# A causal mask preset by ScalarE, and expert outputs accumulated by the DMA

## The chip, the cores and the metric

The kernel runs on one core of a Trainium2 chip. The metric is the device time of one execution in microseconds (us), the median of several runs. Engines are called as the profile calls them: PE (TensorE, matmuls), DVE (VectorE), ACT (ScalarE), POOL (GpSimd, which also issues indirect DMAs) and SP (SyncE, which issues plain DMAs). Each engine works through its own queue in order; between engines there are semaphores only.

## What is computed

One block of a gated cross-attention network, for 16 sequences of 56 tokens (896 tokens) of 256 values.

```python
x = x + tanh(g_xattn) * xattn(layernorm(x), ctx)       # 16 heads of 16; causal
x = x + tanh(g_ffn) * (moe(layernorm(x)) + shared(layernorm(x)))

# xattn
scores = where(causal, q @ k.T / 4, lowest)            # 56 x 56 for each sequence and head
out = softmax(scores) @ v;  return out @ Wout.T
# moe: 32 experts, each token sends itself to 4 of them, an expert keeps its first 64
y = w2[e] (silu(w1[e] x) * (w3[e] x))                  # 128 hidden
return sum over a token's kept experts of weight * y   # a token that found no room adds nothing
# shared: silu(x Wg) * (x Wu) @ Wd, 256 hidden
```

## The kernel before

The order of the work is written out by hand for each engine, and so are all semaphores. There is no planner.

**Attention.** Eight tiles of two sequences each (128 rows, 64 a sequence, 56 used). The scores of all 16 heads of a tile lie in two PSUM banks of 128x448. PE first writes the causal mask into each bank by a matmul of the identity with a bf16 mask tile (`scores`, L623) and then adds sixteen score matmuls to it (L625 to L631). DVE takes the row maxima and subtracts them (`softmax_shift`, L1214), one half of the heads after the other, out of the banks into SBUF; its last subtraction raises `probs_raw`, which frees the banks for the next tile and starts ACT's exponential (`exp_scores`, L1018). PE transposes the probabilities (`transpose_probs`), ACT copies them out (`copy_pT`), PE multiplies them with the values, transposes and projects. PE's loop over tiles works in this order: transposes of tile i-1, projection of tile i-2, scores of tile i+1. In the first tiles ACT's queue also holds table loads (L1044, L1048); in tiles 5 to 7 it holds the second normalisation (`normalise_x1`, `guess_rstd`), and PE's loop the transposes and logits of the router (`transpose_h2`, `logits`), which wait for ACT's copies (`copy_h2T`).

**Routing.** DVE picks the experts of each token, PE counts positions, and a table says for each slot of an expert (64 slots) which token and which of the token's four choices it holds (`entry`).

**Experts.** Sixteen pairs of experts. POOL gathers the 128 token rows of a pair from HBM by an indirect DMA (`gather`, L486). PE transposes them and multiplies (`gate_up`), ACT and DVE do the activation (`silu`, L1097, and `times_up`, L1443), PE multiplies again (`down`), ACT weighs the result with the slot weight (`weigh`). DVE works out slot weights for groups of three pairs, once all three gathers have landed (`slot_weights`, L1423; the last group is pairs 13 to 15). Results go back to token order in two ways:
- The first nine pairs (`NSENT`) are sent: POOL writes each slot's row of 256 values into `parts` in HBM, four planes of 896 rows, one for each choice of a token (`send`, L494). No two rows go to the same place, so sends don't wait for each other. `parts` is zeroed at the start of the kernel by SP (L361), ahead of the expert weights in the same queue.
- The other seven are combined on PE by matmuls with a one-hot matrix (`combine`, L897), which DVE builds (`slot_tokens`), fourteen a pair.

POOL's order is nine gathers (`AHEAD`), then send 0, gather 9, send 1, gather 10 and so on to gather 15 behind send 6, then sends 7 and 8 (L508 to L513). When all sends have landed, SP loads `parts` back in four loads (L396); DVE adds the four planes of each in two instructions (`add_parts`, L1461), in rounds `ADD_AT` of its own loop over pairs, and at the end adds the sum to PE's accumulators (L1487), which SP and ACT store.

Of the kernel before, what the change touches and what calls it, by code (L numbers as in the profile page):

```python
# [40 lines left out]
F = 128  # L41
# [29 lines left out]
def flamingo_block(nc, x, ctx, g_xattn, g_ffn, wq, wkv, wout, gate_w, gate_bias, w1, w2, w3,  # L71
                   sh_gate, sh_up, sh_down, out):
    stack = ExitStack()
    with stack:
# [87 lines left out]
        partrow = sb("partrow", [P, NPAIR], I32)  # L162

        NPARTE = TOPK * H * NC // (HC * 2 * F)
        parts_sb = sbv(sbv(w13_sb[:, 0:NPARTE], "p e c g f -> p (e c g f)"), "p (t k n) -> p t k n", k=TOPK, n=H)

# [62 lines left out]
        parts = nc.dram_tensor("parts", (TOPK * NTOK, H), F32).ap()  # L229
# [28 lines left out]
        eoh_ready, pos_done, placed = sem("eoh_ready"), sem("pos_done"), sem("placed")  # L258
        ev_ready, split_ready, exp_read = sem("ev_ready"), sem("split_ready"), sem("exp_read")
# [9 lines left out]
        ADD_AT = [NPAIR - 2, NPAIR - 1, NPAIR, NPAIR + 1]  # L269
# [3 lines left out]
        NCONST = 25  # L273
# [73 lines left out]
        def _(sp):  # L347
# [13 lines left out]
            sp.dma_start(parts.rearrange("(i p) c -> p i c", p=P), zero_rows[:, :, 0:H].to_broadcast([P, TOPK * NC, H])).then_inc(parts_zeroed, 16)  # L361
# [32 lines left out]
            parts_v = parts.rearrange("(t p k) c -> p t k c", p=P, k=TOPK)  # L394
# [8 lines left out]
        def _(pool):  # L403
# [47 lines left out]
            const(pool.tensor_scalar(noexp[:, :], valid[:, :], -NO_EXPERT, NO_EXPERT, ALU.mult, ALU.add))  # L451
            assert made[0] == NCONST - 1, made[0]
# [41 lines left out]
            def send(i):  # L494

                if i == 0:
                    pool.wait_ge(parts_zeroed, 16)
                    pool.wait_ge(partrow_ready, 1)
                pool.wait_ge(ob_copied, i + 1)
                pool.indirect_dma_start(  # L500
                    out=parts, out_offset=bass.IndirectOffsetOnAxis(ap=partrow[:, i:i + 1], axis=0),
                    in_=obw[:, i % NOB, :], in_offset=None, bounds_check=TOPK * NTOK - 1, oob_is_err=False,
                ).then_inc(part_sent[i % NOB], 16)
# [13 lines left out]
        def _(pe):  # L517
# [93 lines left out]
            def scores(t):  # L611
                if t == 0:
                    wait_banks(pe, S_BANK, S_BANK + 1)
                    wait_job(pe, "q", 0, 0)
                    wait_job(pe, "q", 0, 1)
                    pe.wait_ge(zero_tile, 2)
                else:
                    pe.wait_ge(probs_raw, t)
                if t == NT // 2:
                    wait_job(pe, "q", 1, 0)  # L620
                    wait_job(pe, "q", 1, 1)
                pe.wait_ge(kblk_ready, HC * (t + 1))
                for r in range(P // ROWS):  # L623
                    mm(bank[S_BANK + r][:, 0:HPC * S], ident_bf[:, :], causal[:, :, :].rearrange("p h k -> p (h k)"), True, False)
                for c in range(HC):  # L625
                    for r in range(P // ROWS):
                        part = slice(r * ROWS, (r + 1) * ROWS)
                        for b in range(2):
                            q0 = t * TT + b * S
                            last = mm(bank[S_BANK + r][b * BP:(b + 1) * BP, c * HPR * S:(c + 1) * HPR * S], qT[part, c, q0:q0 + BP],  # L630
                                      kblk[part, t % 2, c, b * HPR * S:(b + 1) * HPR * S], False, c == HC - 1)  # L631
                last.then_inc(scores_done, 1)
# [291 lines left out]
        def _(act):  # L924
# [92 lines left out]

            def exp_scores(t):  # L1018
                act.wait_ge(probs_raw, t + 1)
                nc.scalar.activation(probs[:, t % 2, :, 0:S], probs[:, t % 2, :, 0:S], ACT.Exp, scale=SCALE).then_inc(probs_ready, 1)  # L1020
# [110 lines left out]
        def _(dve):  # L1131
# [82 lines left out]
            def softmax_shift(t, routing):  # L1214
# [12 lines left out]
                for c in range(HC):  # L1227
                    ins = nc.vector.tensor_tensor(probs[:, t % 2, c * HPC:(c + 1) * HPC, 0:S], heads[c],  # L1228
                                                  rowmax[:, c * HPC:(c + 1) * HPC].unsqueeze(2).to_broadcast([P, HPC, S]), ALU.subtract)
                    if c == HC - 1:  # L1230
                        ins.then_inc(probs_raw, 1)
                    turn(routing)
# [179 lines left out]
            with nc.allow_low_precision(reason="sums of two whole numbers below 4096"):  # L1412
# [5 lines left out]
            nc.vector.scalar_tensor_tensor(out=partrow[:, :], in0=empty[:, :], scalar=-float(TOPK), in1=entryf[:, :],  # L1418
                                           op0=ALU.add, op1=ALU.add).then_inc(partrow_ready, 1)
            dve.wait_ge(tokens_ready, 1)  # L1420
            nc.vector.tensor_copy(tokenf[:, :], token[:, :]).then_inc(partrow_ready, 1)
# [11 lines left out]
            def slot_tokens(i):  # L1433

                if i == NSENT:
                    dve.wait_ge(iota_ready, 1)
                    dve.wait_ge(partrow_ready, 2)
# [23 lines left out]
            def add_parts(n):  # L1461

                t0, t1 = PARTS[n]
                p4 = parts_sb[:, t0:t1]
                dve.wait_ge(parts_in[n], 16)
                link(nc.vector.tensor_tensor(p4[:, :, 0:2], p4[:, :, 0:2], p4[:, :, 2:4], ALU.add))  # L1466
                link(nc.vector.tensor_tensor(p4[:, :, 0], p4[:, :, 0], p4[:, :, 1], ALU.add))  # L1467
# [45 lines left out]
```

## Time and profile before

| | |
|---|---|
| median of 3 runs | 155.04 us (155.03 to 155.06) |
| profiled execution | 154.76 us |
| its span | 153.0 us |
| granted PE clock, mean | 0.997 |
| PE busy | 135.6 us, 89% |
| DVE busy | 102.2 us, 67% |
| ACT busy | 66.4 us, 43% |
| POOL busy | 57.2 us, 37% |

The span is what the trace covers; the profiled execution's own time is 1.76 us longer. A busy share is an average over the whole span; no engine's share says what bounds a stage. The times in the trace are counted from the start of the span.

### The profile page before, as it was taken

To read this page: it belongs to the slowest core of one execution; us is meant where nothing else is said; L and a number is where in the kernel's file an instruction comes from. 1 tells how busy PE (TensorE), PEld (TensorE's weight loads), DVE (VectorE), ACT (ScalarE), POOL (GpSimd) and SP (SyncE) were. 2 spreads that over 40 slices of the span, in tenths; PEclk is the share of its full clock that TensorE was granted. 3 is DMA by queue.
4 is the path that set the end of the run, shared out by engine and by line. 5 is a ranking of instruction groups with operands and counts; after the bars stand their busy time and mean duration, and the time that the engine had idled before them with its cause. 6 is when DMAs were issued, how large, how long until landed. Compare 5 with 4: busy or idle time off the path is not lost.

```text
span 153.0 us, 3529 instructions
## 1 busy us (share of the span) xinstructions
PE 135.6 (89%) x1267; PEld 89.9 (59%) x1267; DVE 102.2 (67%) x345; ACT 66.4 (43%) x147; POOL 57.2 (37%) x86
## 2 busy tenths in 40 slices
PE   5778999999999888887889998889999999999980
PEld 5765555666677566664554575644444446666770
DVE  0089959877788988996899998122322327489971
ACT  0429868673464693624571412133534442221200
POOL 7976704442144000024100071777787774000000
PEclk9999999999999999999999999999999999999998
DMA  4999999999999999960466000244333222896007
GB/s 107 193 245 385 386 349 298 298 311 313 311 242 318 317 308 299 345 233 3 120 181 183 4 0 4 71 110 106 105 93 90 78 66 77 283 417 265 0 2 240
DMA packets 36151, 29.65 MB, mean 194 GB/s; under 512 B 4534, under 2 KB 34522, under 8 KB 36134
## 3 DMA queue, kind: packets, MB, share of 16 engines
q1 hardware_dynamic: 32664, 25.50, 56.1%
q0 software_dynamic: 1200, 3.00, 7.2%
q10 hardware_dynamic: 2270, 0.93, 2.6%
q8 instruction: 10, 0.16, 0.4%
q14 instruction: 7, 0.06, 0.1%
HBM read 22.14 MB, written 7.63 MB: 195 GB/s over the span
## 4 chain that ended last, share of the span: by engine, by line
DVE 28%; PE 27%; issue 15%; POOL 10%; DMA 10%; ACT 4%; SPq 2%; POOLq 1%; DVEq 0%; ACTq 0%
PE bank L519 23%; POOL slot_room L488 7%; DMA x_sb<-in_x 5%; PE bank L522 4%; DMA w_sb<-parts 3%; POOL parts L500 3%; DVE w_sb L1466 3%; ACT pT_room L933 2%; DVE w_sb L1467 2%; DMA parts<-kT,partrow 2%; DVE best L1286 2%; DVE onehot L1440 2%; DVE rowmax L1221 1%; DVE score L1280 1%; DVE probs_room L1487 1%
## 5 line engine op out<-in xcount | busy, mean ns | idle before, releaser
L462 POOL TENSOR_TENSOR kroom<-kT,rowmask 128x448 f32<-128x448 f32 x16 | 14.6, 933 | 16.1 <-PE bank L519 15.0
L488 POOL DMA_INDIRECT slot_room<-token_rows,token x16 | 16.4, 1025 | 8.7 <-issue 4.3
L1445 DVE TENSOR_TENSOR ctxT_room<-ctxT_room,bank 128x128 f32<-128x128 f32 x16 | 4.6, 288 | 20.3 <-ACT ctxT_room L1101 20.2
L519 PE MATMUL bank<-w_sb,kroom 128*64 128x256 f32 x128 | 17.4, 391 | 0.7 <-ACT kroom L933 0.4
L519 PE MATMUL bank<-hT,kT 128*128 128x448 f32 x32 | 13.1, 547 | 0.0
L519 PE MATMUL bank<-ob_hi,onehot 128*128 128x256 f32 x49 | 12.7, 296 | 0.3 <-DVE onehot L1440 0.3
L933 ACT ACTIVATE pT_room<-bank 128x512 f32<-128x512 f32 x16 | 8.7, 593 | 8.0 <-PE bank L522 7.9
L519 PE MATMUL bank<-ob_lo,onehot 128*128 128x256 f32 x49 | 12.0, 282 | 0.0
L1221 DVE TENSOR_REDUCE rowmax<-bank 128x8 f32<-128x448 f32 x16 | 9.4, 619 | 3.7 <-PE bank L519 3.7
L483 POOL TENSOR_TENSOR kroom<-eoh,entry_split 128x256 bf16<-128x256 bf16 x8 | 5.2, 674 | 17.5 <-DVE eoh L1310 14.7
L522 PE MATMUL bank<-ident,probs_room 128*128 128x128 f32 x80 | 11.0, 278 | 0.7 <-DVE kT L315 0.7
L519 PEld LDWEIGHTS bank<-w_sb,kroom 128*64 128x64 f32 x128 | 7.9, 136 | 5.6 <-issue 3.3
L519 PEld LDWEIGHTS bank<-ob_hi,onehot 128*128 128x128 f32 x49 | 9.3, 190 | 2.7 <-issue 2.7
L522 PEld LDWEIGHTS bank<-ident,probs_room 128*128 128x128 f32 x80 | 8.8, 141 | 3.5 <-issue 2.4
L519 PE MATMUL bank<-slot_room,pT_room 128*64 128x34 f32 x256 | 9.0, 225 | 1.8 <-ACT pT_room L933 1.8
L519 PE MATMUL bank<-w_sb,ctxT_room 128*64 128x256 f32 x64 | 10.4, 404 | 0.1
L500 POOL DMA_INDIRECT parts<-kT,partrow x9 | 9.3, 1038 | 2.9 <-issue 2.9
L519 PEld LDWEIGHTS bank<-slot_room,pT_room 128*64 128x64 f32 x256 | 8.3, 138 | 3.4 <-issue 3.4
L933 ACT ACTIVATE kroom<-bank 128x256 f32<-128x256 f32 (+1 forms) x17 | 6.6, 390 | 8.3 <-PE bank L522 8.2
L1101 ACT ACTIVATE ctxT_room<-bank 128x128 f32<-128x128 f32 x16 | 4.4, 277 | 12.8 <-PE bank L519 12.8
L519 PE MATMUL bank<-woutT,attn_room 128*128 128x256 f32 x32 | 8.9, 401 | 0.6 <-ACT attn_room L933 0.6
L1228 DVE TENSOR_TENSOR probs_room<-bank,rowmax 128x448 f32<-128x448 f32 x16 | 9.2, 618 | 0.2
(160 smaller groups left out, 278.0 us busy)
## 6 DMA issues: line engine op xcount, KB each, us to landing
w_sb<-in_L_ffn_w SPq DMA_DIRECT2D x32, 256.0 KB, 5.2
w_sb<-in_L_ffn_w SPq DMA_DIRECT2D x8, 512.0 KB, 6.5
parts<-rows SPq DMA_DIRECT2D x1, 3584.0 KB, 16.3
w_sb<-parts SPq DMA_DIRECT2D x3, 1024.0 KB, 7.0
x_dram<-x_sb SPq DMA_DIRECT2D x4, 224.0 KB
token_rows<-rows SPq DMA_DIRECT2D x4, 224.0 KB
probs_room<-x_dram SPq DMA_DIRECT2D x1, 896.0 KB, 6.5
x_sb<-in_x SPq DMA_DIRECT2D x2, 256.0 KB
```

The lines of the kernel that those rows point to most:

```text
L462: pool.tensor_tensor(sbv(kblk[:, t % 2, c, :], "p (b h k) -> p b h k", b=2, h=HPR), src.unsqueeze(2).to_broadcast([P, 2, HPR, S]), rowmask ...
L483: pool.tensor_tensor(EV[n][:, t - t0], EOH[n][:, t - t0].unsqueeze(2).to_broadcast([P, TOPK, 2, E]), entry_split[:, t].unsqueeze(3).to_bro ...
L488: pool.indirect_dma_start(out=gathered[:, i, :], out_offset=None, in_=token_rows, in_offset=bass.IndirectOffsetOnAxis(ap=token[:, i:i + 1] ...
L500: pool.indirect_dma_start(out=parts, out_offset=bass.IndirectOffsetOnAxis(ap=partrow[:, i:i + 1], axis=0), in_=obw[:, i % NOB, :], in_offs ...
L519: return nc.tensor.matmul(out_, lhsT, rhs, start=start, stop=stop, **kw)
L522: return nc.tensor.transpose(out_, in_, ident[0:in_.shape[0], 0:in_.shape[0]])
L933: return nc.scalar.activation(dst, src, ACT.Copy)
L1101: nc.scalar.activation(hid[:, i % 2, :], bank[UP_BANK][:, 0:F], ACT.Silu).then_inc(silu_done, 1)
L1221: ins = nc.vector.tensor_reduce(rowmax[:, c * HPC:(c + 1) * HPC], heads[c], AX.X, ALU.max)
L1228: ins = nc.vector.tensor_tensor(probs[:, t % 2, c * HPC:(c + 1) * HPC, 0:S], heads[c], rowmax[:, c * HPC:(c + 1) * HPC].unsqueeze(2).to_br ...
L1445: nc.vector.tensor_tensor(hid[:, i % 2, :], hid[:, i % 2, :], bank[UP_BANK][:, F:2 * F], ALU.mult).then_inc(hid_ready, 1)
L1466: link(nc.vector.tensor_tensor(p4[:, :, 0:2], p4[:, :, 0:2], p4[:, :, 2:4], ALU.add))
```

## The change

- From tile 1 on PE writes no mask. ACT copies the mask tile into the two score banks, one copy a bank, ahead of the exponential of the tile before. The copy into the first bank waits for DVE's first subtraction (`half_raw`), the second for the second (`probs_raw`); PE's scores wait for both copies (`mask_preset`). Tile 0 keeps its mask matmuls.
- `parts` has two planes in place of four. A slot's row goes to the plane of its expert's parity (`partbase` is the slot's half of the pair less 2), at row 2 x token + parity. Two experts of a token with the same parity meet in one row, so the indirect DMA adds (`compute_op=ALU.add`), and each send waits until the one before has landed. The zeroing and the loads of `parts` are half as large, a part has one add in place of two, and the adds stand in rounds 17, 17, 18 and 18 of DVE's loop in place of 14 to 17.
- DVE makes the row numbers with one instruction more, and after the tokens; POOL makes one constant more at the start.

```diff
@@ constants
-        NPARTE = TOPK * H * NC // (HC * 2 * F)
-        parts_sb = sbv(sbv(w13_sb[:, 0:NPARTE], ...), "p (t k n) -> p t k n", k=TOPK, n=H)
+        NPARTE = -(-2 * H * NC // (HC * 2 * F))
+        parts_sb = sbv(sbv(w13_sb[:, 0:NPARTE], ...)[:, 0:2 * H * NC], "p (t k n) -> p t k n", k=2, n=H)
-        parts = nc.dram_tensor("parts", (TOPK * NTOK, H), F32).ap()
+        parts = nc.dram_tensor("parts", (2 * NTOK, H), F32).ap()
-        ADD_AT = [NPAIR - 2, NPAIR - 1, NPAIR, NPAIR + 1]
+        ADD_AT = [NPAIR + 1, NPAIR + 1, NPAIR + 2, NPAIR + 2]
@@ SP
-            sp.dma_start(parts..., zero_rows[:, :, 0:H].to_broadcast([P, TOPK * NC, H])).then_inc(parts_zeroed, 16)
+            sp.dma_start(parts..., zero_rows[:, :, 0:H].to_broadcast([P, 2 * NC, H])).then_inc(parts_zeroed, 16)
-            parts_v = parts.rearrange("(t p k) c -> p t k c", p=P, k=TOPK)
+            parts_v = parts.rearrange("(t p k) c -> p t k c", p=P, k=2)
@@ POOL
+            const(pool.tensor_scalar(partbase[:, :], myexp[:, 0:1], -2.0, None, ALU.add))
...
                 if i == 0:
                     pool.wait_ge(parts_zeroed, 16)
                     pool.wait_ge(partrow_ready, 1)
+                else:
+                    pool.wait_ge(part_sent[(i - 1) % NOB], 16 * ((i - 1) // NOB + 1))
                 pool.wait_ge(ob_copied, i + 1)
                 pool.indirect_dma_start(
                     out=parts, out_offset=bass.IndirectOffsetOnAxis(ap=partrow[:, i:i + 1], axis=0),
-                    in_=obw[:, i % NOB, :], in_offset=None, bounds_check=TOPK * NTOK - 1, oob_is_err=False,
+                    in_=obw[:, i % NOB, :], in_offset=None, bounds_check=2 * NTOK - 1, oob_is_err=False,
+                    compute_op=ALU.add,
                 ).then_inc(part_sent[i % NOB], 16)
@@ PE, scores(t)
-                    pe.wait_ge(probs_raw, t)
+                    pe.wait_ge(mask_preset, 2 * t)
-                for r in range(P // ROWS):
+                for r in range(P // ROWS if t == 0 else 0):
                     mm(bank[S_BANK + r][:, 0:HPC * S], ident_bf[:, :], causal..., True, False)
@@ ACT
+            def preset_mask(t):
+                for r in range(P // ROWS if t < NT else 0):
+                    act.wait_ge((half_raw, probs_raw)[r], t)
+                    copy(bank[S_BANK + r][:, 0:HPC * S], causal...).then_inc(mask_preset, 1)
+
             def exp_scores(t):
+                preset_mask(t + 1)
                 act.wait_ge(probs_raw, t + 1)
                 nc.scalar.activation(probs..., probs..., ACT.Exp, scale=SCALE).then_inc(probs_ready, 1)
@@ DVE, softmax_shift
-                    if c == HC - 1:
-                        ins.then_inc(probs_raw, 1)
+                    ins.then_inc(probs_raw if c == HC - 1 else half_raw, 1)
@@ DVE, rows of parts
-            nc.vector.scalar_tensor_tensor(out=partrow[:, :], in0=empty[:, :], scalar=-float(TOPK), in1=entryf[:, :],
-                                           op0=ALU.add, op1=ALU.add).then_inc(partrow_ready, 1)
             dve.wait_ge(tokens_ready, 1)
-            nc.vector.tensor_copy(tokenf[:, :], token[:, :]).then_inc(partrow_ready, 1)
+            nc.vector.tensor_scalar(empty[:, :], empty[:, :], partbase[:, 0:1], None, ALU.add)
+            link(nc.vector.tensor_copy(tokenf[:, :], token[:, :]))
+            nc.vector.scalar_tensor_tensor(out=partrow[:, :], in0=tokenf[:, :], scalar=2.0, in1=empty[:, :],
+                                           op0=ALU.mult, op1=ALU.add).then_inc(partrow_ready, 1)
@@ DVE, add_parts
-                link(nc.vector.tensor_tensor(p4[:, :, 0:2], p4[:, :, 0:2], p4[:, :, 2:4], ALU.add))
                 link(nc.vector.tensor_tensor(p4[:, :, 0], p4[:, :, 0], p4[:, :, 1], ALU.add))
```

## Rows read from the trace of the kernel before

**Rows 1.** The page: the span, and the chain that ended last by engine and line

```profile
span 153.0 us, 3529 instructions
DVE 28%; PE 27%; issue 15%; POOL 10%; DMA 10%; ACT 4%; SPq 2%; POOLq 1%; DVEq 0%; ACTq 0%
PE bank L519 23%; POOL slot_room L488 7%; DMA x_sb<-in_x 5%; PE bank L522 4%; DMA w_sb<-parts 3%; POOL parts L500 3%; DVE w_sb L1466 3%; ACT pT_room L933 2%; DVE w_sb L1467 2%; DMA parts<-kT,partrow 2%; DVE best L1286 2%; DVE onehot L1440 2%; DVE rowmax L1221 1%; DVE score L1280 1%; DVE probs_room L1487 1%
```

**Rows 2.** Timeline, tile 1's masks and scores on PE: start, duration, instruction

```profile
25.25 0.54 PE L519 MATMUL bank<-causal,ident_bf 128*128 128x448 bf16 x2
25.72 0.99 PE L519 MATMUL bank<-kroom,qT 64*64 64x224 f32 x16
```

**Rows 3.** Timeline, ACT in the first tiles; in brackets the idle time before

```profile
25.03 0.95 ACT L1020 ACTIVATE probs_room<-probs_room 128x896 f32<-128x896 f32 x1
26.00 1.28 ACT L1044 ACT_TABLE_LOAD   x1
...
32.84 1.08 ACT L933 ACTIVATE pT_room<-bank 128x512 f32<-128x512 f32 x2 [0.73 <-PE bank L522]
```

**Rows 4.** Timeline, ACT and PE in tiles 5 to 7

```profile
50.93 0.95 ACT L1020 ACTIVATE probs_room<-probs_room 128x896 f32<-128x896 f32 x1 [2.00 <-DVE probs_room L1228]
...
56.19 0.94 ACT L1020 ACTIVATE probs_room<-probs_room 128x896 f32<-128x896 f32 x1
...
57.03 0.35 ACT L933 ACTIVATE hT<-bank 128x224 f32<-128x224 f32 x1
...
58.21 0.44 PE L522 MATMUL bank<-ident,rows 128*128 128x128 f32 x2
```

**Rows 5.** Timeline, the first weighing, the first send, the gather behind it

```profile
105.69 0.47 ACT L1117 ACTIVATE kT<-bank,wslot 128x256 f32<-128x256 f32 x1 [0.57 <-PE bank L519]
...
107.07 1.02 POOL L500 DMA_INDIRECT parts<-kT,partrow  x1 [0.44 <-issue]
...
108.40 1.03 POOL L488 DMA_INDIRECT slot_room<-token_rows,token  x1 [0.31 <-issue]
```

**Rows 6.** Groups of ACT instructions by form: busy us, mean ns of one

```profile
L1063 ACT ACTIVATE qT<-bank 128x448 f32<-128x448 f32 x4 | 2.2, 543 | 6.5 <-PE bank L519 6.5
L933 ACT ACTIVATE bank<-probs_room 128x512 f32<-128x512 f32 x3 | 1.7, 595 | 4.4 <-PE bank L519 4.4
...
L933 ACT ACTIVATE bank<-probs_room 128x256 f32<-128x256 f32 x1 | 0.4, 370 | 0.0
```

**Rows 7.** Timeline, SP's first weight load, behind the zeroing of parts

```profile
7.53 8.88 SPq L365 DMA_DIRECT2D w_sb<-in_L_ffn_w  x1
```

**Rows 8.** The chain in order of time, ahead of the first gather: start, us

```profile
93.79 0.19 DVE token L1414
...
94.95 0.32 POOL slot_room L488
```

**Rows 9.** POOL's indirect DMAs: count, median us from issue to landing

```profile
slot_room<-token_rows,token POOLq DMA_INDIRECT x16, 3.1
parts<-kT,partrow POOLq DMA_INDIRECT x9, 2.5
```

**Rows 10.** Timeline, DVE: the last slot weights, the adds, the closing add

```profile
129.44 0.16 DVE L1428 TENSOR_TENSOR wmatch<-slot_room,myexp 128x12 f32<-128x12 f32 x1
...
129.84 0.17 DVE L1431 TENSOR_REDUCE wslot<-wtmp 128x3 f32<-128x12 f32 x1
131.34 0.29 DVE L1445 TENSOR_TENSOR ctxT_room<-ctxT_room,bank 128x128 f32<-128x128 f32 x1 [1.34 <-ACT ctxT_room L1101]
...
135.68 0.69 DVE L1467 TENSOR_TENSOR w_sb<-w_sb 128x512 f32<-128x512 f32 x1
...
147.49 2.21 DVE L1487 TENSOR_TENSOR probs_room<-w_sb,bank 128x512 f32<-128x512 f32 x4 [0.90 <-PE bank L519]
```

**Rows 11.** DMA, 129 to 143 us: SP's queue (packets, MB), the first part load

```profile
q1 hardware_dynamic: 960, 3.67, 68.2%
...
w_sb<-parts SPq DMA_DIRECT2D x1, 1024.0 KB, 4.9
```

More of the change, by code:

```diff
@@ L162, in flamingo_block @@
         partrow = sb("partrow", [P, NPAIR], I32)
-        NPARTE = TOPK * H * NC // (HC * 2 * F)
-        parts_sb = sbv(sbv(w13_sb[:, 0:NPARTE], "p e c g f -> p (e c g f)"), "p (t k n) -> p t k n", k=TOPK, n=H)
+        partbase = sb("partbase", [P, 1])
+        NPARTE = -(-2 * H * NC // (HC * 2 * F))
+        parts_sb = sbv(sbv(w13_sb[:, 0:NPARTE], "p e c g f -> p (e c g f)")[:, 0:2 * H * NC], "p (t k n) -> p t k n", k=2, n=H)
         ident = sb("ident", [P, P])
@@ L258, in flamingo_block @@
         eoh_ready, pos_done, placed = sem("eoh_ready"), sem("pos_done"), sem("placed")
+        half_raw, mask_preset = sem("half_raw"), sem("mask_preset")
         ev_ready, split_ready, exp_read = sem("ev_ready"), sem("split_ready"), sem("exp_read")
@@ L272, in flamingo_block @@
         NIDENT, NEPS = 2, 3
-        NCONST = 25
+        NCONST = 26
         NSENT = 9
@@ L360, in _ @@
             sp.dma_start(token_rows[0:1, :], rows[0:1, 0, :]).then_inc(zero_row_out, 16)
-            sp.dma_start(parts.rearrange("(i p) c -> p i c", p=P), zero_rows[:, :, 0:H].to_broadcast([P, TOPK * NC, H])).then_inc(parts_zeroed, 16)
+            sp.dma_start(parts.rearrange("(i p) c -> p i c", p=P), zero_rows[:, :, 0:H].to_broadcast([P, 2 * NC, H])).then_inc(parts_zeroed, 16)
             for n in range(NWCH):
@@ L630, in scores @@
                             last = mm(bank[S_BANK + r][b * BP:(b + 1) * BP, c * HPR * S:(c + 1) * HPR * S], qT[part, c, q0:q0 + BP],
-                                      kblk[part, t % 2, c, b * HPR * S:(b + 1) * HPR * S], False, c == HC - 1)
+                                      kblk[part, t % 2, c, b * HPR * S:(b + 1) * HPR * S], False, c == HC - 1,
+                                      skip_group_check=t > 0)
                 last.then_inc(scores_done, 1)
@@ L1016, in gate_exp @@
                 last.then_inc(gexp_ready, 1)
+            def preset_mask(t):
+                for r in range(P // ROWS if t < NT else 0):
+                    act.wait_ge((half_raw, probs_raw)[r], t)
+                    copy(bank[S_BANK + r][:, 0:HPC * S], causal[:, :, :].rearrange("p h k -> p (h k)")).then_inc(mask_preset, 1)
             def exp_scores(t):
+                preset_mask(t + 1)
                 act.wait_ge(probs_raw, t + 1)
@@ L1436, in slot_tokens @@
                     dve.wait_ge(iota_ready, 1)
-                    dve.wait_ge(partrow_ready, 2)
+                    dve.wait_ge(partrow_ready, 1)
                 if i >= NSENT + 2:
```

## The prediction

> **What bounds the kernel now.** I read the page first, for the span and the chain of work that ended last [rows 1]; then that chain in order of time, for where it changes engine; then the timeline, engine by engine, wherever the change edits something. The chain is no single engine's: DVE 28%, PE 27%, 15% issue, POOL 10%, DMA 10%. So the span is a row of stages with different limits, and each edit is priced in its own stage. In the attention tiles the reader is to see the two masks on PE directly ahead of the scores [rows 2], and that ScalarE is without a hole around its two table loads and again where the second normalisation shares its queue [rows 3, 4]. From 95 to 127 us the chain is POOL's: nine gathers, then one send and one gather in turn, each 1.02 us of work and 0.31 of gap, so a send every 2.66 [rows 5].
>
> **1. Masks.** Removed: two PE matmuls in each of tiles 1 to 7, 0.47 us from the start of the first to the scores [rows 2]. Added: two ScalarE copies of 128x448 in front of the exponential of the tile before. No such copy is in the trace (bf16 from SBUF into a bank). Its nearest rows are 128x448 from a bank, 0.543, 128x512 into a bank, 0.595, and 128x256 into a bank, 0.370 [rows 6]. I take 0.54, with the other two as ends, and 0.5 from one start to the next. The first copy waits only for half of the subtraction and lies beside the other half; the second stands between the subtraction and both exp(t) and scores(t+1).
> - Tile 1: ScalarE has value copies to do until 25.03 [rows 3]. Two presets then end at 26.05; the scores began at 25.72 [rows 2]: +0.33. exp(0) and the 1.28 us table load behind it slip by 1.0, and a like load follows exp(1). The copy of tile 1's transposed probabilities stands behind that one, at 32.84 with 0.73 idle before it [rows 3]; it comes 0.33 + 1.0 - 0.73 = 0.6 late. scores(3) stands that much later and loses 0.47 of masks: +0.13.
> - Tiles 4 and 5: PE-bound, 0.47 earlier each; scores(5) is 0.8 early.
> - Tile 6: exp(5) waited for the subtraction [rows 4]. That comes some 0.75 earlier, the second preset takes 0.5 of it, so exp(5), and all that ScalarE does behind it, is 0.25 early.
> - Tile 7: ScalarE has no hole ahead of exp(6) at 56.19, so both presets show there: exp(6) and the copy behind it (57.03) come 1.0 - 0.25 = 0.75 later, and that copy ends at 58.15. PE's transpose at 58.21 waits for it [rows 4] and starts where it did. The router's logits come next, unchanged.
>
> Sum of the masks: 0. With a copy of 0.37 every ScalarE step shrinks and about 0.7 us of gain is left; at 0.595, 0.3 is lost. What is late in PE's place is ScalarE.
>
> **2. Zeroing.** Half the bytes. SP's first weight load stands 8.88 us behind it [rows 7], so the weight loads begin about 4.4 us earlier. None of them is among the chain's lines [rows 1], so the experts hide it: 0, and fewer bytes give no reason for a loss.
>
> **3. Sends.** Each of the nine now accumulates, and from the second on POOL waits until the one before has landed. Behind the waiting send on POOL's queue stands the next gather; for that gather wait PE's transposes and DVE's slot weights. Two new costs:
> - Restart. A POOL transfer that really waited shows it: DVE's token instruction ends at 93.96, the gather starts at 94.95 [rows 8], 0.99 us. send(0) agrees: its weighing ended at 106.16, it started at 107.07 [rows 5], 0.91. In today's run of transfers this preparation lies beside the transfer before; after a wait for a landing it is bare. I take 0.9; nothing in these two rows lets it go below 0.
> - Landing. A plain send lands 2.5 us after its start, a gather, which reads HBM, 3.1 [rows 9]. An accumulating send reads HBM as well and then writes it; no row shows one. Lower end: a plain send. Upper end: a gather and a send in series with one issue of 1.0 taken out, 4.6. I take the gather's 3.1, the row that shares the read.
>
> So the interval is I = 3.1 + 0.9 = 4.0 us in place of 2.66. The gather behind send(6) is the last. It starts at 107.07 + 6I + 1.33 (108.40 - 107.07, [rows 5]) and lands 3.1 later. DVE's slot weights for pairs 13 to 15 wait for it; they took 0.57, from 129.44 on, and ahead of the next work, pair 13's product at 131.34, DVE had 1.34 idle [rows 10]. The delay there is D = 107.07 + 6I + 1.33 + 3.1 + 0.57 - 131.34 = 6I - 19.3: nothing up to I = 3.2, then six times the excess. At I = 4.0 it is 4.7 us. DVE's in-order queue hands it on to PE (the next gate_up waits for that product); from there each pair has a combine of fourteen matmuls on PE, so it isn't won back. At the lower end (I = 3.4) D is 1.1, at the upper (5.5) 13.7. The last send lands at 107.07 + 8 x 4.0 + 3.1 = 142.2; the first two part loads, as large together as the first is now, 4.9 later [rows 11], at 147.1. With two adds, the last split, one-hot and combine that is some 150, and the closing add would come at 147.49 + 4.7 = 152.2: hidden behind D.
>
> The Trainium skill puts the price of an add in a DMA elsewhere: in "Collectives: The Full Stack", the section on why ReduceScatter is half of AllGather, the add itself costs no cycles and the second source read on the same ring halves the rate. No run shows it here yet. By it the sum would be that of rival B.
>
> **4. Final adds.** Today two adds a part, the second of them 0.69 us [rows 10]; then that one alone. Today's lie beside PE but for some 0.3 ahead of the last combine. The last two, of which one is a part of half the size, now come behind the last one-hot: 1.1 us in the 0.90 of idle before the closing add [rows 10]. 0.2 - 0.3 = -0.1.
>
> The row numbers (one short instruction more on DVE) and the new constant lie beside waits of several us: 0.
>
> **Sum.** 0 + 0 + 4.7 - 0.1 = +4.6 us on the profiled execution (span 153.0, 154.76 with what lies around it): 159.4. The median of the runs, 155.04, is 0.28 above that execution, so I forecast 159.6.
>
> **Rivals.**
> A. Faster. Place: ScalarE's queue in tiles 6 and 7. With presets of 0.37 about 0.7 of mask gain gets through; it stays only if sends land within 2.3 us, so that I is 3.2 and D nothing. 155.04 - 0.7 - 0.1 = 154.2. For it: the price of a bf16 source isn't shown, and some sends land that early now. Against it: an accumulate has more to do than a plain send. It decides at a preset of 0.45 and I = 3.2.
> B. Only a second read. The part loads move 3.67 MB in 68.2% of 14 us [rows 11], so a send's 128 KB more take 0.34: landing 2.84, I = 3.74, D = 3.1, 158.1. For it: the two reads need not be in series. Against it: a gather is 0.6 slower than a send, more than that.
> C. No extra cost, I = 3.4: D = 1.1, 156.0.
> D. Read, add and write in series: landing 3.6 to 4.6, I = 4.5 to 5.5, D = 7.7 to 13.7: 162.6 to 168.6.
> E. The restart stays hidden: I = 3.1, D = 0, 154.9, no change. Against it: both rows of a real wait.
>
> **Chances.** The forecast and its neighbourhood (158.8 to 161.5) 0.36, B 0.20, C 0.09, D 0.18, A 0.12, E 0.05. About 0.2% (0.3 us) is what a measurement can tell from no change. Faster is A, 0.12; same is E, 0.05; slower is the rest, 0.83. The range runs from C's lower edge, 155.3, to the middle of D, 166.5.
>
> **What would show it.** Sends in POOL's timeline 4.0 us apart and landing after 3.1; DVE's slot weights for the last three pairs waiting 4 to 5 us for a gather; ScalarE's copies into the score banks at 0.54 and the router's first logits where they are now; the closing add 4 to 5 us later. I am wrong if the sends stay within 3.2 us of each other, if the logits move by more than 0.7, or if DVE's last wait is for the part loads.

## The result, and the profile after

The changed kernel takes 163.42 us (median of 4 runs, 162.52 to 164.04) where the kernel before took 155.03 in the same comparison (4 runs, 154.74 to 155.06): a ratio of 1.0528, 95% interval 1.0500 to 1.0555. It is slower by 8.4 us. The forecast was 159.6, slower by 4.6; its sign is right and its range (155.3 to 166.5) holds the time, but its size is little more than half of the loss, and the time lies where rival D stood (162.6 to 168.6).

| | before | after |
|---|---|---|
| profiled execution | 154.76 us | 163.26 us |
| its span | 153.0 us | 161.5 us |
| PE busy | 135.6 us | 134.5 us |
| DVE busy | 102.2 us | 97.7 us |
| ACT busy | 66.4 us | 73.1 us |
| POOL busy | 57.2 us | 62.6 us |

Every engine's busy time has changed as one would think: DVE does half the adds, ACT copies masks, POOL's sends are longer. None of it says where 8.4 us went. The page's chain does: DMA was 10% of it and is now 30%, 21% of it the sends alone, against 2% [rows 1].

```profile
span 161.5 us, 3521 instructions
DMA 30%; PE 20%; DVE 20%; issue 10%; ACT 10%; POOL 4%; SPq 3%; POOLq 1%; DVEq 0%; ACTq 0%
...
L505 POOL DMA_INDIRECT parts<-kT,partrow x9 | 14.3, 1588 | 14.3 <-DMA parts<-kT,partrow 13.8
...
parts<-kT,partrow POOLq DMA_INDIRECT x9, 3.8
```

The third line is the group of the nine sends: 14.3 us busy, 1588 ns each (1.02 us before, [rows 5]), and in front of them 14.3 us of idle POOL, 13.8 of it for the landing of the send before. The last line is their median time from issue to landing: 3.8 us, 2.5 before [rows 9].

The timeline of POOL shows one period, and the last two transfers that others wait for (start, duration, instruction, idle before it and what ended it):

```profile
107.74 1.65 POOL L505 DMA_INDIRECT parts<-kT,partrow  x1 [0.46 <-issue]
109.70 1.06 POOL L491 DMA_INDIRECT slot_room<-token_rows,token  x1 [0.31 <-issue]
112.42 1.58 POOL L505 DMA_INDIRECT parts<-kT,partrow  x1 [1.67 <-DMA parts<-kT,partrow]
...
134.91 1.59 POOL L505 DMA_INDIRECT parts<-kT,partrow  x1 [1.58 <-DMA parts<-kT,partrow]
136.81 1.04 POOL L491 DMA_INDIRECT slot_room<-token_rows,token  x1 [0.31 <-issue]
139.29 1.59 POOL L505 DMA_INDIRECT parts<-kT,partrow  x1 [1.44 <-DMA parts<-kT,partrow]
143.84 1.56 POOL L505 DMA_INDIRECT parts<-kT,partrow  x1 [2.96 <-DMA parts<-kT,partrow]
```

From the first send to the eighth, at 139.29, there are seven intervals, 31.55 us: 4.51 each, where before it was 2.66 [rows 5]. The interval is a landing (3.8) and a restart (0.7). The last gather goes out at 136.81, behind send(6).

DVE's timeline shows who pays:

```profile
140.06 0.17 DVE L1442 TENSOR_TENSOR wmatch<-slot_room,myexp 128x12 f32<-128x12 f32 x1 [5.03 <-DMA slot_room<-token_rows,token]
...
140.55 0.28 DVE L1459 TENSOR_TENSOR ctxT_room<-ctxT_room,bank 128x128 f32<-128x128 f32 x1
...
151.58 0.69 DVE L1480 TENSOR_TENSOR w_sb<-w_sb 128x512 f32<-128x512 f32 x1 [0.75 <-DMA w_sb<-parts]
152.97 0.69 DVE L1480 TENSOR_TENSOR w_sb<-w_sb 128x512 f32<-128x512 f32 x1 [0.70 <-DMA w_sb<-parts]
...
154.82 1.15 DVE L1480 TENSOR_TENSOR w_sb<-w_sb 128x512 f32<-128x512 f32 x2
156.01 2.21 DVE L1500 TENSOR_TENSOR probs_room<-w_sb,bank 128x512 f32<-128x512 f32 x4
```

The last slot weights wait 5.03 us for that last gather, and pair 13's product stands at 140.55 where it stood at 131.34 [rows 10]. Then the first two adds wait as well, 0.75 and 0.70 us, this time for the part loads, which SP could issue only behind the last landing. The closing add comes 8.52 us later than before (156.01 for 147.49, [rows 10]). Two waits on DVE follow one another, then, and the profile alone doesn't say what each is worth.

### The profile page after: what moved, and what is told of

Same layout as the page of the kernel before. It is cut to its first block, busy times and chain, and to the rows that moved or that the text cites. A ratio compares the mean times of both kernels' runs of the same rounds, so it can differ in the third digit from the quotient of the medians.

```text
span 161.5 us, 3521 instructions
## 1 busy us (share of the span) xinstructions
PE 134.5 (83%) x1251; PEld 88.9 (55%) x1253; DVE 97.7 (60%) x342; ACT 73.1 (45%) x161; POOL 62.6 (39%) x87
## 4 chain that ended last, share of the span: by engine, by line
DMA 30%; PE 20%; DVE 20%; issue 10%; ACT 10%; POOL 4%; SPq 3%; POOLq 1%; DVEq 0%; ACTq 0%
DMA parts<-kT,partrow 21%; PE bank L525 17%; DMA x_sb<-in_x 5%; POOL slot_room L491 4%; DMA w_sb<-parts 4%; PE bank L528 3%; ACT pT_room L940 2%; ACT bank L940 2%; ACT probs_room L1034 2%; DVE best L1299 1%; DVE score L1293 1%; DVE probs_room L1500 1%; ACT hT L940 1%; DVE eidx L1320 1%; ACT rows L944 1%
## 5 line engine op out<-in xcount | busy, mean ns | idle before, releaser
L465 POOL TENSOR_TENSOR kroom<-kT,rowmask 128x448 f32<-128x448 f32 x16 | 14.6, 933 | 15.4 <-PE bank L525 14.3
L505 POOL DMA_INDIRECT parts<-kT,partrow x9 | 14.3, 1588 | 14.3 <-DMA parts<-kT,partrow 13.8
L525 PE MATMUL bank<-w_sb,kroom 128*64 128x256 f32 x128 | 18.2, 407 | 1.8 <-ACT kroom L940 1.5
L525 PEld LDWEIGHTS bank<-w_sb,kroom 128*64 128x64 f32 x128 | 8.4, 141 | 7.0 <-issue 3.3
L525 PE MATMUL bank<-w_sb,ctxT_room 128*64 128x256 f32 x64 | 10.9, 420 | 0.0
L528 PE MATMUL bank<-ident,slot_room 128*128 128x128 f32 x32 | 6.9, 297 | 4.0 <-DMA slot_room<-token_rows,token 4.0
L525 PE MATMUL bank<-kroom,qT 64*64 64x224 f32 x128 | 7.9, 362 | 2.0 <-ACT bank L940 2.0
```

What stands on the lines that cost most here:

```text
L465: pool.tensor_tensor(sbv(kblk[:, t % 2, c, :], "p (b h k) -> p b h k", b=2, h=HPR), src.unsqueeze(2).to_broadcast([P, 2, HPR, S]), rowmask ...
L505: pool.indirect_dma_start(out=parts, out_offset=bass.IndirectOffsetOnAxis(ap=partrow[:, i:i + 1], axis=0), in_=obw[:, i % NOB, :], in_offs ...
L525: return nc.tensor.matmul(out_, lhsT, rhs, start=start, stop=stop, **kw)
L528: return nc.tensor.transpose(out_, in_, ident[0:in_.shape[0], 0:in_.shape[0]])
```

## The experiments

Each is compared with runs of the kernel before on the same chip, so the ratios are what to compare: the kernel before took 155.0 to 155.4 us there. Differences in us between kernels from different chips are rounded.

| kernel | sends | planes | adds in rounds | us | ratio, 95% interval |
|---|---|---|---|---|---|
| before | plain, no wait | 4 | 14 to 17 | 155.03 | 1 |
| late adds | plain, no wait | 4 | 17, 18 | 159.34 | 1.0240 (1.0196 to 1.0283) |
| wait, early adds | plain, wait | 4 | 14 to 17 | 163.78 | 1.0553 (1.0513 to 1.0593) |
| wait, late adds | plain, wait | 4 | 17, 18 | 159.34 | 1.0237 (1.0167 to 1.0308) |
| accumulation, early adds | adding, no wait | 4 | 14 to 17 | 162.34 | 1.0455 (1.0415 to 1.0495) |
| accumulation, late adds | adding, no wait | 4 | 17, 18 | 159.18 | 1.0253 (1.0206 to 1.0300) |
| after, plain sends | plain, wait | 2 | 17, 18 | 155.04 | 0.9981 (0.9940 to 1.0022) |
| **after** | adding, wait | 2 | 17, 18 | 163.42 | 1.0528 (1.0500 to 1.0555) |
| after, early adds | adding, wait | 2 | 14 to 17 | 171.53 | 1.1025 (1.0933 to 1.1117) |
| after, two gathers a send | adding, wait | 2 | 17, 18 | 163.64 | 1.0511 (1.0434 to 1.0587) |

### The mask edit alone

The kernel before with the mask edit of the change (`preset_mask`, the wait on `mask_preset`, `half_raw`), and nothing else of it.

> The kernel before with the mask edit alone: the masks of tiles 1 to 7 come from ScalarE, the sends are as before. Theory: the masks are worth nothing, because what PE saves in tiles 3 to 5 ScalarE gives back in tiles 1, 6 and 7; the router's first logits come as long after the first scores as before (38.4 us), the time is 155.0 +- 0.3 us. Rival: the 0.6 us by which the changed kernel's first logits are later (59.71 against 59.10) belongs to the masks; then 155.7. Second rival, a gain of the masks that the trace of the changed kernel hides: 154.3 or less.

Measured: 155.45 us, ratio 0.9998 (0.9980 to 1.0017). The masks are worth nothing that can be measured, so the loss lies in the rest of the change: the sends, the planes and the adds.

### The wait without the accumulation

```diff
+                else:
+                    pool.wait_ge(part_sent[(i - 1) % NOB], 16 * ((i - 1) // NOB + 1))
```

> The kernel before with one thing added: each plain send (four planes, no add) waits until the one before has landed. Theory: the interval is landing plus restart, 2.5 + 0.7 to 0.9 = 3.2 to 3.4 us, so the delay of the last gather is 0 to 1.1 us: 155.0 to 156.1. Rival (the wait as such is the whole loss, whatever the send does): 161 to 163. Rival (the restart is hidden): 155.0 with sends 2.7 apart.

Measured: 163.78 us. This theory failed by 8 us, and the time lies near the rival that blames the wait as such. Yet the sends behaved as the theory said: 3.1 to 3.8 us apart, 3.3 on average, landing after 2.5. The timeline of DVE in this kernel shows why:

```profile
133.09 0.17 DVE L1430 TENSOR_TENSOR wmatch<-slot_room,myexp 128x12 f32<-128x12 f32 x1 [2.35 <-DMA slot_room<-token_rows,token]
...
142.21 1.23 DVE L1468 TENSOR_TENSOR w_sb<-w_sb 128x1024 f32<-128x1024 f32 x1 [7.16 <-DMA w_sb<-parts]
...
156.16 2.21 DVE L1489 TENSOR_TENSOR probs_room<-w_sb,bank 128x512 f32<-128x512 f32 x4 [0.89 <-PE bank L521]
```

The first add, still in round 14, waits 7.16 us for its part load. Behind it in DVE's queue stand the products of pairs 14 and 15 and all the splits and one-hots that PE waits for. I had counted the gathers' delay and not the other thing that late sends make late.

### The accumulation without the wait

```diff
                     in_=obw[:, i % NOB, :], in_offset=None, bounds_check=TOPK * NTOK - 1, oob_is_err=False,
+                    compute_op=ALU.add,
```

> The kernel before with accumulating sends into the four planes and no wait between them. Theory: POOL's own work on a send grows from 1.02 to 1.59 us, so sends come 1.59 + 0.31 + 1.04 + 0.31 = 3.25 us apart, the last gather is late by 0.8 us: 155.4 to 156.0, and landings stay at 3.8. Rival (reading and adding in HBM slows the gathers and the part loads by itself): 158 or more with gathers landing well after 3.1 us.

Measured: 162.34 us, a miss of the same kind. The sends were 3.25 us apart as expected, which is their own POOL work, a gather's and two gaps, and landed after 3.8. The first add waited 6.76 us:

```profile
141.21 1.23 DVE L1467 TENSOR_TENSOR w_sb<-w_sb 128x1024 f32<-128x1024 f32 x1 [6.76 <-DMA w_sb<-parts]
```

### The same two with the adds late, and late adds alone

```diff
-        ADD_AT = [NPAIR - 2, NPAIR - 1, NPAIR, NPAIR + 1]
+        ADD_AT = [NPAIR + 1, NPAIR + 1, NPAIR + 2, NPAIR + 2]
```

The wait, with late adds:

> The kernel before with a wait between its plain sends (four planes of parts, its two adds for each part kept), as in the run that took 163.8, but with the adds moved to the rounds 17 and 18. Theory (that run lost its time to the first add, which stood in round 14 and waited 7.16 us for the part loads): the loads have landed by 143 to 144, before round 17; what is left is the gathers' delay of about 1 us and what four double adds (1.9 us each) cost when they stand together at the end: 155.5 to 158. Rival (the wait itself holds back the end, and the add was only where it showed): 161 to 164.

Measured: 159.34 us, between the two expectations: 4.4 us of the loss are gone, and more is left than the theory allowed. The accumulation, with late adds:

> The kernel before with sends that accumulate, into its four planes, no wait between them, and its adds moved to the rounds 17 and 18. Theory (an accumulating send costs time only where a wait makes the next one stand behind its landing; without one the longer landing lies once behind the last send): sends 3.2 to 3.3 us apart, the last landing near 136.5, part loads landed before round 17, and what is left is what the eight adds cost together at the end, as in the run of plain sends that wait with late adds: 158.5 to 159.8. Rival (accumulating sends slow one another, or the loads behind them, also without a wait): 161 to 164.

Measured: 159.18 us, as expected. Late adds in the kernel before, with plain sends that don't wait:

> The kernel before with nothing changed but the rounds of its adds: 17, 17, 18 and 18 in place of 14 to 17. Sends stay plain and without waits, four planes, two adds a part. Theory (neither the wait alone nor the accumulation alone costs anything once the adds stand late; the 4 us that both of those runs keep, 159.3 and 159.2, are the price of eight adds together at the end): 158.8 to 159.6. Rival (late adds cost little, and the wait or the accumulation costs the rest): 155.0 to 157.5.

Measured: 159.34 us, as expected. So the three kernels with four planes and late adds are one and the same in time. Here are DVE's rows of the last one, from pair 14's product on:

```profile
135.72 0.29 DVE L1445 TENSOR_TENSOR ctxT_room<-ctxT_room,bank 128x128 f32<-128x128 f32 x1 [1.83 <-ACT ctxT_room L1101]
...
144.04 1.22 DVE L1466 TENSOR_TENSOR w_sb<-w_sb 128x1024 f32<-128x1024 f32 x1
...
151.71 0.42 DVE L1467 TENSOR_TENSOR w_sb<-w_sb 128x256 f32<-128x256 f32 x1
152.16 2.22 DVE L1487 TENSOR_TENSOR probs_room<-w_sb,bank 128x512 f32<-128x512 f32 x4
```

Eight adds stand between 144.04 and 152.13 with one split and one-hot among them and no wait over 0.2 us, and they end right ahead of the closing add. Some 4 us (2.4% by the ratio) are what eight adds cost when they stand at the end. The wait alone, and the accumulation alone, cost nothing beside that: with adds that are not in the way, a delay of the gathers of 1 us or so disappears. Pair 13's product is 1.1 us late with the wait (132.89) and 1.0 with the accumulation (132.80, against 131.77 in the last kernel), and pair 14's stands at 135.84 and 135.72, where the last kernel has 135.72.

### The changed kernel with plain sends

```diff
                     in_=obw[:, i % NOB, :], in_offset=None, bounds_check=2 * NTOK - 1, oob_is_err=False,
-                    compute_op=ALU.add,
```

> The changed kernel with sends that overwrite instead of accumulating; the wait between sends, the two planes and the late adds stay. It leaves out the adding of two parts that meet in one row. Theory (what costs is that a wait holds an accumulating send's landing, 3.8 us, and its own 1.59 us of POOL; a plain send lands in 2.5 and takes 1.02): sends 3.25 to 3.3 us apart, the last landing near 138, part loads landed by 143, before the adds of rounds 17 and 18 come up; the gathers are some 1.0 us late for pair 13. Time 155.0 to 156.8. Rival (the wait costs by itself, whatever the send does, as the run with plain sends that wait, 163.8, would say taken by itself): 160 to 164. Rival (late adds cost time of their own at the end): 157 to 159 with DVE never waiting over 0.5 us after pair 13.

Measured: 155.04 us, ratio 0.9981 (0.9940 to 1.0022): all of the loss is gone with one argument of one instruction, while the wait stays. The kernel leaves out the addition of two parts that meet in one row; everything else is that of the changed kernel. The rows of POOL and DVE:

```profile
parts<-kT,partrow POOLq DMA_INDIRECT x9, 2.4
...
114.56 1.03 POOL L505 DMA_INDIRECT parts<-kT,partrow  x1 [0.79 <-DMA parts<-kT,partrow]
...
117.82 1.02 POOL L505 DMA_INDIRECT parts<-kT,partrow  x1 [0.90 <-DMA parts<-kT,partrow]
...
134.96 0.99 POOL L505 DMA_INDIRECT parts<-kT,partrow  x1 [2.23 <-DMA parts<-kT,partrow]
...
133.06 0.17 DVE L1441 TENSOR_TENSOR wmatch<-slot_room,myexp 128x12 f32<-128x12 f32 x1 [3.08 <-DMA slot_room<-token_rows,token]
...
133.56 0.28 DVE L1458 TENSOR_TENSOR ctxT_room<-ctxT_room,bank 128x128 f32<-128x128 f32 x1
...
135.71 0.29 DVE L1458 TENSOR_TENSOR ctxT_room<-ctxT_room,bank 128x128 f32<-128x128 f32 x1 [0.69 <-ACT ctxT_room L1114]
...
144.04 1.41 DVE L1479 TENSOR_TENSOR w_sb<-w_sb 128x512 f32<-128x512 f32 x2
146.53 1.15 DVE L1479 TENSOR_TENSOR w_sb<-w_sb 128x512 f32<-128x512 f32 x2
147.72 2.21 DVE L1499 TENSOR_TENSOR probs_room<-w_sb,bank 128x512 f32<-128x512 f32 x4
```

Most sends stand 3.1 to 3.3 us apart (117.82 - 114.56 is 3.26; the average of all eight intervals is 3.4), the last one 8.9 us ahead of that of the changed kernel. DVE still waits once, 3.08 us, for a gather, but the adds wait for nothing: at 144.04 the part loads are there. Four single adds at the end cost nothing that shows where eight cost some 4 us: that is what the second half of the change, two planes, is worth, and it pays only for the late place of the adds. It is neither the wait nor the accumulation that is dear, but a wait that lasts as long as an accumulating send lands. (That the accumulation without a wait costs nothing rests on the run with four planes; with two planes it was not run.)

This trace also shows two things on the late gathers. A small delay is won back: pair 13's product, at 133.56, is 1.8 us later than in the kernel with late adds and sends that don't wait (131.77), and pair 14's, at 135.71, is where that kernel has it (135.72). PE was busy for 3.00 of every 3 us from 115 to 148, so it had other work in its queue. And set beside the changed kernel, which differs in the one argument, it divides the loss. Pair 14's product is 6.70 us later there:

```profile
142.41 0.29 DVE L1459 TENSOR_TENSOR ctxT_room<-ctxT_room,bank 128x128 f32<-128x128 f32 x1 [0.39 <-ACT ctxT_room L1115]
```

The one-hot ahead of the first add is as much later, and the closing add 8.29 (156.01 - 147.72). So the late gathers bring 6.7 us to the end (0.24 of it was there at the first send), and the two waits for the part loads the other 1.6.

### The two costs in the changed kernel, one taken away

Two gathers behind each send until all sixteen are out, so that no gather is late:

```diff
-                if AHEAD + i < NPAIR:
-                    gather(AHEAD + i)
+                for j in range(AHEAD + 2 * i, min(AHEAD + 2 * i + 2, NPAIR)):
+                    gather(j)
```

> The changed kernel with two gathers behind each send until all sixteen are issued, instead of one; the sends, their waits, the accumulation and the late adds stay. In the changed kernel DVE waits 5.03 us at 140.06 for a gathered table of slots, and the last gather started at 136.81, behind send(6). Here the last gather stands behind send(3), some 13.5 us earlier, so the waits of DVE for gathers should be gone (under 0.5 us, the product of pair 13 back at 131 to 132.5). Theory (two bounds lie side by side at the end: the gathers' delay and the last landing with the part loads behind it, 147.9 + 4.5 = 152.4): the sends still land last at 147 to 148.5, the adds wait for the part loads instead, and the time stays within a microsecond of the changed kernel: 162.3 to 163.6. Rival (only the gathers bind, and what lies behind the last send overlaps the work): back to 155.5 to 157. Rival (two gathers more in the queue push each send out by a gather's own work, 1.0 us each in the first four intervals): 164 to 166.

Measured: 163.64 us, the changed kernel's time, 0.04 above the range expected. The gathers' waits are gone, pair 13's product stands at 131.91, and DVE then reaches its first add 6.6 us sooner and waits for the part loads instead:

```profile
131.91 0.29 DVE L1459 TENSOR_TENSOR ctxT_room<-ctxT_room,bank 128x128 f32<-128x128 f32 x1 [1.33 <-ACT ctxT_room L1115]
...
151.71 0.69 DVE L1480 TENSOR_TENSOR w_sb<-w_sb 128x512 f32<-128x512 f32 x1 [7.45 <-DMA w_sb<-parts]
153.10 0.69 DVE L1480 TENSOR_TENSOR w_sb<-w_sb 128x512 f32<-128x512 f32 x1 [0.70 <-DMA w_sb<-parts]
...
156.35 1.47 DVE L1500 TENSOR_TENSOR probs_room<-w_sb,bank 128x512 f32<-128x512 f32 x2 [0.21 <-PE bank L525]
```

The first add starts at 151.71; in the changed kernel it was 151.58. So the last send's landing with the part loads behind it is a bound by itself, and taking away DVE's wait of 5.03 us for a gather won nothing that shows. Up to 0.8 us of this time is another cost, though: PE stood idle from 148 to 154 while DVE waited, and its last combine then ran at a lower granted clock. Windows of PE in this kernel (stretch, its length, PE busy and number of instructions, granted clock, DMA share, GB/s):

```profile
148.00:151.00 3.00, 0.00 (x0) 0.98 0.54 182
154.00:157.00 3.00, 1.95 (x9) 0.50 0.20 76
```

In the changed kernel the granted clock was 1.00 in both stretches. Here two of the closing adds wait for PE, and the last one ends at 159.01 in place of 158.22. The other half, late gathers with the part loads in time, was not run; the 6.7 us above are read from two traces.

The adds of the changed kernel moved back to rounds 14 to 17:

> The changed kernel with the four adds of parts put back into the rounds 14 to 17 in which the kernel before has them. Theory (DVE works in the order of its queue, so an add in round 14 that waits for the part loads holds back the products of pairs 14 and 15 and all behind them, as in the run with plain sends that wait, where 7.16 us of waiting at 142.21 led to a closing add at 156.16): the first add can start at 151.6 at the earliest, the closing add then stands about 13.4 us behind it, at 165; time 170 to 173. Rival (the part loads are late whatever DVE does behind them, and the work behind the adds overlaps): 163 to 165. Rival (the adds' place doesn't matter as DVE has been waiting for gathers anyway): within 0.5 of the changed kernel.

Measured: 171.53 us, and the closing add at 164.51 where the theory had 165.

```profile
151.78 0.69 DVE L1480 TENSOR_TENSOR w_sb<-w_sb 128x512 f32<-128x512 f32 x1 [9.40 <-DMA w_sb<-parts]
...
164.51 2.21 DVE L1500 TENSOR_TENSOR probs_room<-w_sb,bank 128x512 f32<-128x512 f32 x4 [0.89 <-PE bank L525]
```

The adds wait for the same loads, which land at the same time, but now with three rounds of work queued behind them. The late place of the adds saves the change some 8 us. PE's clock has a share in it that no run isolates: PE was busy for 0.14 us from 145 to 151, and the granted clock was 0.50 from 148 to 157.

### Presets where they pay

The mask edit is worth nothing as a whole; the prediction had it gain in the middle tiles and lose it again around the table loads and in tiles 6 and 7. So this is the kernel before with presets in some tiles only:

```diff
+        PRESET = [3, 4, 5]
...
-                for r in range(P // ROWS):
+                for r in range(0 if t in PRESET else P // ROWS):
...
+                for r in range(P // ROWS if t in PRESET else 0):
+                    act.wait_ge((half_raw, probs_raw)[r], t)
```

> The kernel before with ScalarE's masks in tiles 3, 4 and 5 alone, where its queue has holes; tiles 1, 2, 6 and 7 keep PE's masks. Theory: three tiles gain up to 0.47 us each, nothing is given back behind a table load or in front of exp(5) and exp(6), and the router's logits come some 1.2 us earlier: 153.6 to 154.4, say 153.9. Rival: DVE, not PE, sets the pace of these tiles once the masks are gone, so that at most one 0.47 gets through: 154.6 to 155.0.

Measured: 154.15 us, ratio 0.9914 (0.9889 to 0.9938), faster than both kernels. PE's scores in that kernel:

```profile
36.59 0.99 PE L521 MATMUL bank<-kroom,qT 64*64 64x224 f32 x16
...
41.13 0.99 PE L521 MATMUL bank<-kroom,qT 64*64 64x224 f32 x16
...
45.66 0.99 PE L521 MATMUL bank<-kroom,qT 64*64 64x224 f32 x16
```

They come every 4.54 us, where it was 4.91 in the kernel before (36.07 and 40.98 in its trace). With tiles 2 to 5:

> The kernel before with the mask copied ahead by ScalarE for the score banks of tiles 2 to 5, where the run of tiles 3 to 5 took 0.991 of before. Theory (a preset pays where ScalarE has spare time ahead of the scores and costs where table loads stand behind it, in tiles 1 and 2): no better than with three tiles, 154.0 to 154.8. Rival (each tile's preset takes some 0.4 us off PE): 153.4 to 153.9.

Measured: 154.50 us, ratio 0.9970 (0.9944 to 0.9996): worse than three tiles, as the theory had it (the two intervals just miss each other). With tiles 4 and 5:

> The kernel before with the mask copied ahead by ScalarE for the score banks of tiles 4 and 5 alone. Theory (each of the tiles 3, 4 and 5 takes some 0.4 us off PE's path): 0.4 us slower than with three tiles, 154.4 to 154.9. Rival (only one of the three pays): the same as with three tiles, 153.8 to 154.3.

Measured: 154.19 us, ratio 0.9945 (0.9919 to 0.9970). The time is in the rival's range, the ratio is 0.003 above that of three tiles, and the two intervals overlap, so the times leave open whether tile 3 pays. The traces suggest that it does, and that tile 2 costs: from the first scores to the router's first logits it is 38.44 us in the kernel before, 37.70 with presets in tiles 4 and 5, 37.32 with tile 3 too, and 37.84 with tile 2 as well. That is one execution each.

## Why the prediction was right in sign and short in size

**Masks: right.** Predicted 0, measured a ratio of 0.9998. The price too: the presets take 0.99 us for two, 0.54 was taken for one.

```profile
25.59 0.99 ACT L940 ACTIVATE bank<-causal 128x448 f32<-128x448 bf16 x2
...
57.71 0.99 PE L525 MATMUL bank<-kroom,qT 64*64 64x224 f32 x16 [0.27 <-ACT bank L940]
58.83 0.44 PE L528 MATMUL bank<-ident,rows 128*128 128x128 f32 x2
59.71 1.02 PE L525 MATMUL bank<-gwT,hT 128*56 128x32 f32 x32 [0.45 <-ACT hT L940]
```

The transposes of tile 7 start at 58.83 and the logits at 59.71, each about 0.6 later than the places the prediction had kept (58.21 in [rows 4], and 0.9 behind it). The first send is 0.67 late too (107.74, 107.07 in [rows 5]). Nearly all of it is there ahead of the edit: the first preset starts at 25.59, where ScalarE took up exp(0) at 25.03 [rows 3], so 0.56 of it was there before any preset ran. It is scatter of one execution as far as the traces tell: the kernel with plain sends that wait has no edit ahead of that place and takes up exp(0) at 25.95. From the first scores to the first logits it is 38.37 us in the changed kernel, 38.35 with the mask edit alone and 38.44 before. The condition in the prediction, logits moved by more than 0.7, isn't met.

**Zeroing: right.** It lands 5.7 us sooner, and the kernel with two planes and plain sends is no faster than before.

**Sends: the mechanism was right and its size was not.** The delay D of pair 13's product was to be 4.7 us. It is 9.21 (140.55 for 131.34, [rows 10]), or 8.54 without the late first send. By the prediction's own terms:
- Landing, taken at 3.1 from the gather, is 3.8. That is the term that failed: +4.2 over six intervals. The bounds held it (2.5 to 4.6). The gather was taken because it also reads HBM; nothing in the rows said that reading, adding and writing back would cost no more than reading does.
- Restart, taken at 0.9, is 0.71: -1.1 over six. The interval is 4.51, predicted 4.0. Of the two rows behind the 0.9, send(0) showed no restart: POOL was at its last gather until 106.62, and the row has 0.44 of idle put down to issue [rows 5].
- A send's own work on POOL was left at 1.02 and is 1.59. So the gather stands 1.90 behind its send and not 1.33: +0.57. The prediction priced the landing of an accumulating send and forgot its issue.
- The gather's landing and the slot weights differ by 0.1.

Sum: 4.2 - 1.1 + 0.57 + 0.1 = 3.8, which takes 4.7 to 8.5.

That the closing add moved by 8.52 as well is partly chance. The text said that D isn't won back, and the changed kernel with plain sends shows 1.8 us of such a delay won back by pair 14. What stands in its place at the end is the wait for the part loads, 1.6 us, which the text had at nothing.

**"Hidden behind D": wrong.** The text said that the part loads, landed at 147.1, were hidden, and that it would be wrong if DVE's last wait were for them. It is for them. Taking the gathers' delay away altogether leaves the time where it was, so they are a second bound beside the first, not behind it. An interval moves the last gather six times and the last landing eight times, with the landing itself once more; at 4.0 us the text had 150 against 152.2 for them, and half a microsecond more in the interval closes most of the gap. The rest was too short as well: the text allowed 2.9 us from the landed loads to the closing add, and from the first add to it the trace has 4.43. A quantity that grows faster than the one that binds should have been followed up to the upper end of the range, not compared at one point.

**The adds' place: missing.** The step on the final adds gave -0.1 for the whole edit. Only the count of the adds was weighed, and the place was taken as given. It is worth some 8 us in the changed kernel, and with four planes it would cost some 4. The sum wasn't hurt, as both the place and the count are in the changed kernel, and the tail behind pair 13 is 0.7 shorter than before, where 0.1 was forecast; but my first two experiments fell for it.

**Rivals.** A, C and E are excluded by the interval. B had landing 2.84 and 158.1; the landing of 3.8 excludes it. It was the case that the Trainium skill spoke for, in "Collectives: The Full Stack", under why ReduceScatter is half of AllGather: an add in the DMA engine costs no cycles of its own, only its second source read. Here the accumulating send lands 1.3 us later than a plain one, where B had 0.34 for the second read; what the rest goes into no run shows. D, a landing of 3.6 to 4.6 and a time of 162.6 to 168.6, has both numbers, at its lower end. That reading, adding and writing stand in series, as D says, is not shown by that. It had a chance of 0.18, and the forecast 0.36. The upper end of the range was called the middle of D, which is 165.6 and not 166.5; nothing hangs on that.

## What to carry to other kernels

Before two transfers are put one behind the other's landing, ask what the interval multiplies: here six intervals stand ahead of the last gather and eight ahead of the last landing, and each consumer has to be priced over the whole range of the interval. Removing a long wait is worth nothing where a second one is ready a little behind it; an experiment that takes one of them away says so at once. And an instruction that waits in an in-order queue costs what stands behind it: the same late load cost some 8 us more three rounds earlier. The Trainium skill has a rule for this in "DMA: Bandwidth & Descriptors", under rules for kernel authors: issue the DMA early, compute, and wait on its semaphore late. The run with early adds agrees, with its wait of 9.40 us. But late has a price of its own if the work that waits is large: some 4 us here for eight adds, and nothing that shows for four.

## What the runs showed of the hardware

An indirect DMA that adds costs more in both places where a plain one costs something: 1.59 us of POOL in place of 1.02, and 3.8 us from issue to landing in place of 2.5, for up to 128 rows of 1 KB into HBM. Both numbers are the same with and without a wait. Without one, the longer landing doesn't slow the sends that follow: they stand 3.25 us apart, which is POOL's own work:

```profile
107.50 1.65 POOL L500 DMA_INDIRECT parts<-kT,partrow  x1 [0.44 <-issue]
109.45 1.05 POOL L488 DMA_INDIRECT slot_room<-token_rows,token  x1 [0.31 <-issue]
110.81 1.59 POOL L500 DMA_INDIRECT parts<-kT,partrow  x1 [0.30 <-issue]
```

(Timeline of POOL in the kernel with accumulation, no wait and late adds.)

After a wait PE's clock was lower. Windows of the changed kernel (stretch, its length, PE busy and number of instructions, granted clock, DMA share, GB/s):

```profile
121.00:124.00 3.00, 3.00 (x22) 1.00 0.15 23
124.00:127.00 3.00, 0.60 (x4) 1.00 0.31 65
127.00:130.00 3.00, 2.63 (x11) 0.54 0.39 61
130.00:133.00 3.00, 2.68 (x17) 0.89 0.17 23
133.00:136.00 3.00, 2.73 (x22) 1.00 0.29 59
```

PE had been at its upper level (2.4 GHz) with a granted clock of 1.00. It was busy for 0.60 of 3 us while a gather was late, and in the next 3 us the granted clock was 0.54, so most of them at the lower level (1.2 GHz). By 133 it is back. In this kernel the loss is not seen at the end, since DVE waits for the next late gather anyway. Where the end did follow such a fall, two traces bound it: up to 0.8 us in the kernel with two gathers a send, and up to 0.9 in the one with plain sends that wait and early adds. There PE was idle from 139 to 142, the granted clock was 0.55, 0.50 and 0.81 in the three windows of 3 us from 142, and first to closing add took 13.95 us, 13.06 before. No run here isolates the price.
